# Both layer norms of an attention stage: applied on GpSimd by passes over 1024 columns, not on ScalarE tile by tile

## The chip, the cores and the metric

The kernel runs on one core of a Trainium2 chip. The metric is device time in microseconds of one execution, the median of several runs. A core has TensorE (matmuls, transposes), VectorE, ScalarE, GpSimd and SyncE, each with its own stream of instructions; they wait for each other by semaphores only. In the profile's rows they are PE (and PEld, its weight loads), DVE, ACT, POOL and SP.

## The reference

A chain of six blocks on 16 images of 128 channels and 32 x 32 pixels: two convolution blocks, then, on 1024 tokens an image, softmax attention, a mixture of experts, a decaying linear attention and a second mixture. The change lies in the attention block and in the norm ahead of the first mixture:

```python
def _ln_t(v, eps=1e-05):
    m = jnp.mean(v, axis=-1, keepdims=True)
    s = jnp.var(v, axis=-1, keepdims=True)
    return (v - m) / jnp.sqrt(s + eps)
...
t = t + _L2_attn_ref(_ln_t(t), L2_attn_Wq, L2_attn_Wk, L2_attn_Wv, L2_attn_Wo)
t = t + _L2_ffn_ref(_ln_t(t), L2_ffn_Wg, L2_ffn_bg, L2_ffn_W1, L2_ffn_b1, L2_ffn_W2, L2_ffn_b2)
```

The attention has 8 query heads and 2 key heads of 16 channels; its softmax is over 1024 keys. The mean and the variance of a norm are over a token's 128 channels.

## The kernel before, in words

The program is written engine by engine, without a scheduler: the order in each engine's stream is that of the code, and waits on semaphores are written out. Six stages follow each other; the change is in `attention_stage`, which runs from about 315 to 2720 us of the profile.

The tokens of all images stay in SBUF in `T` (tile `tokens`): 128 partitions, 1024 columns an image, which are 8 tiles of 128 tokens by 128 channels. Each engine calls `body(n)` for n from -1 to 16. One call does the 32 steps of image n and, between them, finishes image n - 1 (`finish`), prepares image n + 1 (`prepare`) and makes the norm of image n + 2 (`norm_ahead`). Images 3 to 12 run in a loop of two images a turn, the others are written out.

In a step TensorE makes four matmuls of scores into `ps_s` (L1197), from which ScalarE makes exponentials in two instructions (L1153, tile `probs`), and then 16 products with the values (L1212) of the step before. Between them it makes four matmuls for the row maxima into the two banks of `ps_m` (L1185), which VectorE reduces one by one (L920). A maxima matmul waits until the reduction two before it has freed its bank. One more PSUM bank, `ps_x`, is passed round for everything else: transposes, projections, output, gate logits.

When the maxima of half an image are complete, VectorE joins them (L1025), TensorE transposes them (L1264), and VectorE splits them into three bf16 parts with five small instructions, L1009 to L1020, of 32 partitions by 128 columns (`minus_maxima`, at steps 13 and 29). SyncE writes the parts out and back into the rows of `qs` (L756, L759).

There are two norms an image, k = 0 ahead of the attention and k = 1 ahead of the first mixture. Each has four parts. VectorE makes statistics (L893) and aggregates (L900, tile `mv`), at steps 10 and 11 for k = 1 of image n - 1 and at 26 and 27 for k = 0 of image n + 2. GpSimd makes from them the scales `rstd` and `shift` (`scales`, L814 to L820). ScalarE applies them (`normalise`, L1095): eight activations a norm, one a tile, with the tile's scale and shift as operands of one number a partition, four at step 13 or 29 and four at the next, each time ahead of that step's exponentials. TensorE transposes the rows `xn` (L1171): for k = 1 at steps 15 and 16 of the same image, for k = 0 at steps 0 and 1 of the next image's call.

GpSimd has more work in the stage: the third bf16 parts of the projections (L827), the counting of tokens by expert (L835, L838), the places in the experts' lists (L845 to L853), and the scatter of the normalised rows k = 1 to these lists by 16 indirect DMAs (L862), which stands behind the scales of k = 0 in its stream.

Of the kernel before, what the change touches and what calls it, by code (L numbers as in the profile page):

```python
# [61 lines left out]
def wait_apart(eng, s, value, passed):  # L62


    eng.wait_ge(s, value)
    eng.sem_inc(passed, 1)
# [474 lines left out]
MAX_FROM = 12  # L541
MAX_HALF = 16
MAX_PER_STEP = 2 * MAXES // MAX_HALF
STATS_AT, NORM_AT = 26, 29
STATS2_AT, NORM2_AT = 10, 13
GATE_AT = 20
SLOTS_AT = 25

# [7 lines left out]
def attention_stage(nc, T, route, slots_in, ident, dram):  # L556
# [3 lines left out]
    with ExitStack() as ctx:  # L560
# [65 lines left out]
        stats_done = [sem(f"b_stats_done{k}") for k in range(2)]  # L626
        mv_done = [sem(f"b_mv_done{k}") for k in range(2)]
        rstd_done = [sem(f"b_rstd_done{k}") for k in range(2)]
        xn_done = [sem(f"b_xn_done{k}") for k in range(2)]
        xn_used = [sem(f"b_xn_used{k}") for k in range(2)]  # L630
        x_ready = sem("b_x_ready")
# [157 lines left out]
        @block.gpsimd  # L789
        def _(pool):  # L790
            pool.memset(wo[:], 0.0).then_inc(wo_zero, 1)
            pool.memset(mhalf[:], -0.5).then_inc(const, 1)
            pool.memset(eps[:], EPS_T).then_inc(const, 1)
            pool.memset(zero[:], 0.0).then_inc(const, 1)
            pool.memset(vs[:], 1.0).then_inc(const, 1)
            pool.wait_ge(const, 4)
            pool.memset(ks[STACK:P, :, :], 1.0).then_inc(const, 1)
            pool.wait_ge(const, 5)
            pool.iota(iota[:], [[1, E]], base=0, channel_multiplier=0,
                      allow_small_or_imprecise_dtypes=True).then_inc(const, 1)  # L800
            pool.iota(route["base"][:], [[REGION, E]], base=0, channel_multiplier=0,
                      allow_small_or_imprecise_dtypes=True).then_inc(const, 1)
            pool.memset(ones[:], 1.0).then_inc(const, 1)
            pool.memset(taken[:], 0.0).then_inc(const, 1)
            pool.memset(earlier[:], 0.0).then_inc(const, 1)
            pool.wait_ge(const, 10)
            pool.affine_select(out=tri[:], in_=ones[:], compare_op=ALU.is_ge, fill=0.0, base=-1,
                               pattern=[[1, P]], channel_multiplier=-1).then_inc(const, 1)

            def scales(m, k):  # L810

                wait_apart(pool, mv_done[k], m + 1, passed)
                positive(pool, xn_done[k], TILES * m)
                nc.gpsimd.tensor_tensor(rstd[k][:], mv[k][:, :, 1], eps[:], ALU.add).then_inc(rstd_done[k], 1)  # L814
                pool.wait_ge(rstd_done[k], 4 * m + 1)
                nc.gpsimd.tensor_tensor(rstd[k][:], rstd[k][:], mhalf[:], ALU.pow).then_inc(rstd_done[k], 1)
                pool.wait_ge(rstd_done[k], 4 * m + 2)
                nc.gpsimd.tensor_tensor(shift[k][:], mv[k][:, :, 0], rstd[k][:], ALU.mult).then_inc(rstd_done[k], 1)
                pool.wait_ge(rstd_done[k], 4 * m + 3)
                nc.gpsimd.tensor_tensor(shift[k][:], zero[:], shift[k][:], ALU.subtract).then_inc(rstd_done[k], 1)  # L820

            def part_three(dst, rows, m, k, half):

                n = 4 * m + 2 * k + half
                cols = slice(half * HALF, half * HALF + HALF)
                wait_apart(pool, part2_done, n + 1, passed)
                nc.gpsimd.tensor_tensor(dst[:, 2, cols], rest[0:rows, half, :], dst[:, 1, cols],  # L827
                                        ALU.subtract).then_inc(part3_done, 1)

            def count_earlier(m):  # L830

                g0 = (TILES + 1) * m
                pool.wait_ge(hits_done, m + 1)
                positive(pool, rank_copied, m)
                nc.gpsimd.tensor_tensor(taken[:, 0:TILES], hit[:, 0], hit[:, 1], ALU.add).then_inc(prefix_step, 1)  # L835
                for j in range(TILES):
                    pool.wait_ge(prefix_step, g0 + j + 1)
                    nc.gpsimd.tensor_tensor(earlier[:, j + 1], earlier[:, j], taken[:, j], ALU.add  # L838
                                            ).then_inc(prefix_step, 1)

            def pick_places(m):

                pool.wait_ge(rank_copied, m + 1)
                positive(pool, picked_done, 4 * m)
                nc.gpsimd.tensor_tensor(  # L845
                    place[:], rank[:, 0:TILES],
                    route["base"][:].rearrange("p (a e) -> p a e", a=1).broadcast_to([P, TILES, E]),
                    ALU.add).then_inc(picked_done, 1)
                pool.wait_ge(picked_done, 4 * m + 1)
                positive(pool, slot_summed, m)  # L850
                for k in range(2):
                    nc.gpsimd.tensor_tensor(picked[:, k], place[:], hit[:, k], ALU.mult).then_inc(picked_done, 1)
                nc.gpsimd.tensor_tensor(route["base"][:], route["base"][:], rank[:, TILES], ALU.add  # L853
                                        ).then_inc(picked_done, 1)

            def scatter(m):

                pool.wait_ge(slot_done, m + 1)
                wait_apart(pool, xn_done[1], TILES * (m + 1), passed)
                for k in range(2):  # L860
                    for j in range(TILES):
                        nc.gpsimd.indirect_dma_start(  # L862
                            out=slots_in, out_offset=bass.IndirectOffsetOnAxis(
                                ap=slot[:, k * TILES + j:k * TILES + j + 1], axis=0),
                            in_=xn[1][:, j * P:(j + 1) * P], in_offset=None).then_inc(scattered, 16)

            def body(n, parity):
                finish, prepare, steps = parts_of(n)
                if isinstance(n, int) and n < 0:
                    scales(0, 0)  # L870
                if prepare:
                    for k, dst, rows in ((0, q_parts, P), (1, k_parts, KV * DK)):
                        for half in range(2):
                            part_three(dst, rows, n + 1, k, half)
                if finish:
                    scales(n - 1, 1)
                    count_earlier(n - 1)
                    pick_places(n - 1)
                if norm_ahead(n):
                    scales(n + 2, 0)  # L880
                if finish:
                    scatter(n - 1)

            pool.wait_ge(const, 11)
            images(pool, body)
            pool.wait_ge(scattered, 2 * TILES * 16 * IMAGES)

        @block.vector
        def _(dve):
            def statistics(m, k, half):  # L890
# [3 lines left out]
                if half == 0:  # L894
                    return
                last.then_inc(stats_done[k], 1)
                positive(dve, xn_done[k], TILES * m)
                wait_apart(dve, stats_done[k], m + 1, passed)
                for j in range(TILES):
                    last = nc.vector.bn_aggr(mv[k][:, j, :], stats[k][:, j, :])  # L900
# [180 lines left out]
        def _(act):  # L1081
# [2 lines left out]
                act.wait_ge(x_ready, u + 1)  # L1084
                nc.scalar.activation(dst, ps_x[:], ACT.Copy).then_inc(x_free, 1)

            def normalise(m, k, half):

                if half == 0:
                    act.wait_ge(rstd_done[k], 4 * m + 4)  # L1090
                    positive(act, xn_used[k], m)
                    if k:
                        positive(act, scattered, 2 * TILES * 16 * m)
                for j in range(half * TILES // 2, (half + 1) * TILES // 2):
                    nc.scalar.activation(xn[k][:, j * P:(j + 1) * P], T[:, ds(m * PX + j * P, P)], ACT.Identity,  # L1095
                                         scale=rstd[k][:, j:j + 1], bias=shift[k][:, j:j + 1],
                                         ).then_inc(xn_done[k], 1)

            def part_one(dst, rows, m, k, half, n, name, scale):
                act.wait_ge(x_ready, use(n, name) + 1)  # L1100
                positive(act, stacked, 192 * m)
# [31 lines left out]
            def body(n, parity):  # L1133
                finish, prepare, steps = parts_of(n)
                m = n + 1
                if isinstance(n, int) and n < 0:
                    normalise(0, 0, 0)
                    normalise(0, 0, 1)
                for s in range(STEPS):
                    for name in filled_at(n, s - 1):  # L1140
                        read_out(n, name, 1 - parity)
                    for at, there, image, k in ((NORM_AT, norm_ahead(n), n + 2, 0), (NORM2_AT, finish, n - 1, 1)):
                        if there and s in (at, at + 1):
                            normalise(image, k, s - at)
                    if s == FINISH_FILLS["logits"] + 2 and finish:
                        act.wait_ge(g_step, 7 * (n - 1) + 3)
                        nc.scalar.activation(expo[:], gap[:], ACT.Exp).then_inc(gap_exp, 1)
# [13 lines left out]
        def _(pe):  # L1161
# [2 lines left out]
                positive(pe, x_free, use(n, name))  # L1164

            def transposes(n, m, k, name, half):
                pe.wait_ge(xn_done[k], TILES * m + 4 * (half + 1))
                fill(n, name)
                for j in range(4):
                    c = half * HALF + j * P  # L1170
# [1919 lines left out]
```

## Time and profile before

| what | value |
|---|---|
| median of 3 runs | 5341.34 us (5337.74 to 5351.51) |
| profiled execution, own time | 5343.79 us |
| its span, first to last instruction | 5342.0 us |
| PE busy | 4279.9 us (80%) |
| DVE busy | 3406.8 us (64%) |
| ACT busy | 2109.6 us (39%) |
| POOL busy | 2023.3 us (38%) |
| mean granted TensorE clock | 0.902 |

Busy time is summed over all six stages, and matmuls overlap each other, so that a busy PE is not one at its peak. The idle time of an engine is counted ahead of the instruction that it waited with, and put down to the instruction that released it.

### The profile page before, as it was taken

What the parts mean: (1) busy time and instruction counts of PE and PEld (TensorE: products, weight loads), DVE (VectorE), ACT (ScalarE), POOL (GpSimd) and SP (SyncE); (2) the same over time, 40 slices, a digit from 0 to 9 for tenths busy, and PEclk for the clock granted to TensorE, in tenths of its full rate; (3) what the DMA queues carried; (4) which work ended last, traced back from release to release, by engine and by line L of the source; (5) the groups of instructions that cost most, each with busy time, mean ns of one, the idle gap of its engine ahead of it and who ended that gap; (6) DMA issues with size and microseconds to landing.
All of it is one profiled execution on the core that took longest, in us unless ns stands there. A gap on an engine that the chain in (4) does not pass through costs nothing. (4 is left out here: it accounts for less than half of the span.)

```text
span 5342.0 us, 79757 instructions
## 1 busy us (share of the span) xinstructions
PE 4279.9 (80%) x24362; PEld 2131.5 (40%) x24362; DVE 3406.8 (64%) x7618; ACT 2109.6 (39%) x3100; POOL 2023.3 (38%) x2141
## 2 busy tenths in 40 slices
PE   1448988888888888888737775388888887999999
PEld 0112333333233233333235554145445454666665
DVE  6838877777777777787434443656566555666665
ACT  1014555545445544555534443022222222333333
POOL 0300111211212212112133333377777773666665
PEclk9958999989898988999869998699999997999999
DMA  2951111111111011111022221000000000000000
GB/s 94 384 161 24 28 29 30 32 32 32 32 31 26 22 26 32 30 28 34 12 75 68 68 67 61 10 26 24 24 24 25 24 18 28 20 20 20 20 20 20
DMA packets 132999, 237.93 MB, mean 45 GB/s; under 512 B 27632, under 2 KB 32952, under 8 KB 132600
## 3 DMA queue, kind: packets, MB, share of 16 engines
q1 hardware_dynamic: 115736, 200.51, 13.9%
q0 software_dynamic: 16384, 33.59, 2.2%
q8 instruction: 162, 2.65, 0.2%
q14 instruction: 141, 1.16, 0.1%
q10 hardware_dynamic: 576, 0.02, 0.0%
HBM read 89.74 MB, written 144.31 MB: 44 GB/s over the span
## 5 line engine op out<-in xcount | busy, mean ns | idle before, releaser
L920 DVE TENSOR_REDUCE b_halfmax<-b_ps_m 128x1 f32<-128x512 f32 x2048 | 1344.1, 685 | 504.8 <-PE b_ps_m L1185 324.3
L1153 ACT ACTIVATE b_probs<-b_ps_s 128x1024 f32<-128x1024 f32 x1024 | 995.7, 1019 | 851.2 <-PE b_ps_s L1197 635.5
L1185 PE MATMUL b_ps_m<-b_ks,b_qs 96*128 96x512 bf16 x2048 | 845.8, 414 | 337.4 <-DVE b_halfmax L920 284.4
L1212 PE MATMUL b_ps_o<-b_probs,b_vs 128*32 128x256 f32 x8192 | 691.4, 416 | 8.5 <-ACT b_probs L1153 7.5
L1197 PE MATMUL b_ps_s<-b_qs,b_ks 99*128 99x512 bf16 x2048 | 648.2, 400 | 7.6 <-ACT b_probs L1153 4.8
L1894 POOL TENSOR_TENSOR e_act_lo<-e_act,e_act_hi 128x512 fp32r<-128x512 f32 x384 | 519.0, 1352 | 352.6 <-DVE e_act_hi L1823 352.6
L1185 PEld LDWEIGHTS b_ps_m<-b_ks,b_qs 96*128 96x128 bf16 x2048 | 204.4, 100 | 998.3 <-DVE b_halfmax L920 780.0
L2088 ACT ACTIVATE e_act<-e_ps_h,e_bias 128x512 f32<-128x512 f32 x384 | 263.8, 687 | 522.3 <-PE e_ps_h L2142 522.2
L1991 DVE TENSOR_TENSOR e_act<-e_act,e_ps_g 128x512 f32<-128x512 f32 x384 | 262.9, 685 | 294.4 <-ACT e_act L2088 287.3
L2517 POOL TENSOR_TENSOR d_q_wide<-d_raw,d_tab_q 128x512 f32<-128x512 f32 x256 | 319.3, 1266 | 48.9 <-ACT d_raw L2840 48.9
L814 POOL TENSOR_TENSOR b_rstd<-b_mv,b_eps 128x8 f32<-128x8 f32 x32 | 6.4, 200 | 815.4 <-DVE b_mv L900 815.4
L2947 PE MATMUL d_ps_s<-d_q_wide,d_k_chan 128*128 128x512 f32 x512 | 304.2, 678 | 4.2 <-POOL d_q_wide L2517 4.2
L1212 PEld LDWEIGHTS b_ps_o<-b_probs,b_vs 128*32 128x32 f32 x8192 | 173.5, 112 | 314.0 <-issue 253.8
L2678 DVE TENSOR_TENSOR d_inner<-d_ps_s,d_decay 128x512 f32<-128x512 f32 x256 | 175.1, 684 | 191.8 <-PE d_ps_s L2947 185.5
L1197 PEld LDWEIGHTS b_ps_s<-b_qs,b_ks 99*128 99x128 bf16 x2048 | 205.6, 102 | 216.0 <-issue 48.5
L862 POOL DMA_INDIRECT slots_in<-b_xn,b_slot x256 | 246.9, 964 | 102.2 <-issue 87.0
L2453 POOL DMA_INDIRECT d_y<-slots_out,d_slot_now x256 | 246.5, 963 | 86.3 <-issue 72.8
L1823 DVE CAST e_act_hi<-e_act 128x512 fp32r<-128x512 f32 x384 | 196.6, 512 | 0.0
L1515 DVE SCALAR_TENSOR_TENSOR c_act<-c_ps_h,c_bias,c_half_way 128x512 f32<-128x512 f32 x142 | 106.6, 751 | 134.5 <-ACT c_half_way L1567 132.7
L2152 PE MATMUL e_ps_y<-e_act_hi,e_w_hi 128*128 128x512 f32 x384 | 191.6, 499 | 1.0 <-POOL e_act_lo L1894 1.0
L2132 PE MATMUL e_ps_g<-e_g_rows,e_spread 24*128 24x512 f32 x384 | 190.4, 496 | 0.1
L835 POOL TENSOR_TENSOR b_taken<-b_hit 128x64 bf16<-128x64 f32 x16 | 5.1, 318 | 486.3 <-DVE b_hit L982 486.3
(432 smaller groups left out, 7444.7 us busy)
## 6 DMA issues: line engine op xcount, KB each, us to landing
slots_out<-nothing SPq DMA_DIRECT2D x17, 4096.0 KB, 29.9
b_qs<-b_q_parts SPq DMA_DIRECT2D x96, 256.0 KB, 9.2
c_xin<-slots_in SPq DMA_DIRECT2D x71, 256.0 KB, 2.6
slots_out<-c_y_out SPq DMA_DIRECT2D x71, 256.0 KB, 2.0
b_q_parts<-b_qparts SPq DMA_DIRECT2D x16, 768.0 KB, 3.6
a_x<-in_x_dram SPq DMA_DIRECT2D x8, 1024.0 KB, 10.1
normalised_t<-d_xT SPq DMA_DIRECT2D x16, 512.0 KB
e_xb<-normalised_t SPq DMA_DIRECT2D x32, 256.0 KB, 2.9
```

The source lines that it names most:

```text
L862: nc.gpsimd.indirect_dma_start(out=slots_in, out_offset=bass.IndirectOffsetOnAxis(ap=slot[:, k * TILES + j:k * TILES + j + 1], axis=0), in ...
L920: nc.vector.tensor_reduce(half_max[:, kv, u // 2, u % 2:u % 2 + 1], ps_m[:, u % 2, :], AX.X, ALU.max).then_inc(m_free, 1)
L1153: nc.scalar.activation(probs[:, s % 2, pair * 2 * HALF:(pair + 1) * 2 * HALF], ps_s[:, pair, :], ACT.Exp).then_inc(exp_done, 1)
L1185: nc.tensor.matmul(ps_m[:, u % 2, :], qs[0:STACK, buffer, h * PX + qt * P:h * PX + qt * P + P], ks[0:STACK, buffer, kv * PX + half * HALF: ...
L1197: last = nc.tensor.matmul(ps_s[:, pair, j * HALF:(j + 1) * HALF], ks[0:rows, parity, kv * PX + tt * P:kv * PX + tt * P + P], qs[0:rows, pa ...
L1212: last = nc.tensor.matmul(ps_o[32 * j:32 * j + 32, cols], vs[:, parity, tt, g // 2, :], probs[:, s % 2, j * HALF:(j + 1) * HALF][:, cols], ...
L1894: nc.gpsimd.tensor_tensor(act_lo[:, u % ring_a], act_buf[:, u % RING], act_hi[:, u % ring_a], ALU.subtract).then_inc(lo_done, 1)
L1991: nc.vector.tensor_tensor(act_buf[:, u % RING], act_buf[:, u % RING], ps_g[:, (u // units_of_gate) % 2], ALU.mult).then_inc(weighed, 1)
L2088: nc.scalar.activation(act_buf[:, u % RING], ps_h[:, u % ring_h, 0], ACT.Gelu, bias=bias[:, bias_column(u, 0)]).then_inc(a_ready, 1)
L2453: nc.gpsimd.indirect_dma_start(out=y[:, k, j], out_offset=None, in_=slots_out, in_offset=bass.IndirectOffsetOnAxis(ap=slot_now[:, i:i + 1] ...
L2517: nc.gpsimd.tensor_tensor(q_wide[:, k, c].rearrange("p (j l) -> p j l", j=GH), raw[:, 1:2, c * P:(c + 1) * P].broadcast_to([P, GH, P]), ta ...
L2947: mm(ps_s[:, c % 2], k_chan[:, a % 2, c * P:(c + 1) * P], q_wide[:, a % 2, c], start=True, stop=True).then_inc(s_ready, 1)
```

## The change

ScalarE's `normalise` goes, and GpSimd gets one, called right behind `scales`. It multiplies all 1024 columns of an image by the scales in one pass, waits for it, and adds the shifts in two passes of 512 columns, in place; the scale of a token is spread over its tile's 128 columns by an access pattern with step 0. `xn_done` now counts two halves a norm, not eight tiles, and the waits on it (VectorE's, TensorE's, the scatter's) count the same way. PSUM, the transposes and their steps are untouched.

```diff
+            def normalise(m, k):
+
+                positive(pool, xn_used[k], m)
+                if k:
+                    positive(pool, scattered, 2 * TILES * 16 * m)
+                def by_tile(x):
+                    return x.rearrange("p (t a) -> p t a", a=1).broadcast_to([P, x.shape[1], P])
+
+                rows = xn[k][:].rearrange("p (t c) -> p t c", c=P)
+                pool.wait_ge(rstd_done[k], 4 * m + 4)
+                nc.gpsimd.tensor_tensor(rows, T[:, ds(m * PX, PX)].rearrange("p (t c) -> p t c", c=P),
+                                        by_tile(rstd[k][:]), ALU.mult).then_inc(scaled[k], 1)
+                pool.wait_ge(scaled[k], m + 1)
+                for half in range(2):
+                    tiles = slice(half * TILES // 2, (half + 1) * TILES // 2)
+                    nc.gpsimd.tensor_tensor(rows[:, tiles], rows[:, tiles], by_tile(shift[k][:, tiles]), ALU.add
+                                            ).then_inc(xn_done[k], 1)
...
                 if finish:
                     scales(n - 1, 1)
+                    normalise(n - 1, 1)
                     count_earlier(n - 1)
                     pick_places(n - 1)
                 if norm_ahead(n):
                     scales(n + 2, 0)
+                    normalise(n + 2, 0)
                 if finish:
                     scatter(n - 1)
...
-            def normalise(m, k, half):
-
-                if half == 0:
-                    act.wait_ge(rstd_done[k], 4 * m + 4)
-                    positive(act, xn_used[k], m)
-                    if k:
-                        positive(act, scattered, 2 * TILES * 16 * m)
-                for j in range(half * TILES // 2, (half + 1) * TILES // 2):
-                    nc.scalar.activation(xn[k][:, j * P:(j + 1) * P], T[:, ds(m * PX + j * P, P)], ACT.Identity,
-                                         scale=rstd[k][:, j:j + 1], bias=shift[k][:, j:j + 1],
-                                         ).then_inc(xn_done[k], 1)
...
             def transposes(n, m, k, name, half):
-                pe.wait_ge(xn_done[k], TILES * m + 4 * (half + 1))
+                pe.wait_ge(xn_done[k], 2 * m + half + 1)
```

GpSimd's stream in the call for n = 1, from the norm k = 1 of image 0 to the scatter, before (line, operation, output and inputs, shape, count):

```order
L814 TENSOR_TENSOR b_rstd<-b_mv,b_eps 128x8
L816 TENSOR_TENSOR b_rstd<-b_rstd,b_mhalf 128x8
L818 TENSOR_TENSOR b_shift<-b_mv,b_rstd 128x8
L820 TENSOR_TENSOR b_shift<-b_zero,b_shift 128x8
L835 TENSOR_TENSOR b_taken<-b_hit 128x64
...
L820 TENSOR_TENSOR b_shift<-b_zero,b_shift 128x8
L862 DMA slots_in<-b_xn,b_slot 139264x128 x16
```

The same place now:

```order
L821 TENSOR_TENSOR b_shift<-b_zero,b_shift 128x8
L833 TENSOR_TENSOR b_xn<-tokens,b_rstd 128x1024
L838 TENSOR_TENSOR b_xn<-b_xn,b_shift 128x512 x2
L854 TENSOR_TENSOR b_taken<-b_hit 128x64
...
L821 TENSOR_TENSOR b_shift<-b_zero,b_shift 128x8
L833 TENSOR_TENSOR b_xn<-tokens,b_rstd 128x1024
L838 TENSOR_TENSOR b_xn<-b_xn,b_shift 128x512 x2
L881 DMA slots_in<-b_xn,b_slot 139264x128 x16
```

Three passes stand behind each group of scales, and the scatter stands behind those of k = 0. ScalarE's stream in the call for n = 1, from step 7 to the transposed rows read at step 16, before:

```order
L1153 ACTIVATE b_probs<-b_ps_s 128x1024 x12
L1095 ACTIVATE b_xn<-tokens,b_shift,b_rstd 128x128 x4
L1153 ACTIVATE b_probs<-b_ps_s 128x1024 x2
L1095 ACTIVATE b_xn<-tokens,b_shift,b_rstd 128x128 x4
L1153 ACTIVATE b_probs<-b_ps_s 128x1024 x4
L1085 ACTIVATE b_xT<-b_ps_x 128x512
```

And now:

```order
L1157 ACTIVATE b_probs<-b_ps_s 128x1024 x18
L1107 ACTIVATE b_xT<-b_ps_x 128x512
```

The two groups of four activations are gone, and the exponentials of these steps follow one another. VectorE's and SyncE's streams keep their order.

## Rows read from the trace of the kernel before

**Rows 1.** Page, part 5: busy us, mean ns | idle before, its ender.
```profile
L920 DVE TENSOR_REDUCE b_halfmax<-b_ps_m 128x1 f32<-128x512 f32 x2048 | 1344.1, 685 | 504.8 <-PE b_ps_m L1185 324.3
L1153 ACT ACTIVATE b_probs<-b_ps_s 128x1024 f32<-128x1024 f32 x1024 | 995.7, 1019 | 851.2 <-PE b_ps_s L1197 635.5
```

**Rows 2.** Waits, 900 to 2300 us: total us, times, longest.
```profile
PEld b_ps_m L1185 <- DVE b_halfmax L920: 495.9, 717, 13.4
...
PEld b_ps_o L1212 <- ACT b_probs L1153: 29.3, 84, 0.8
```

**Rows 3.** Timeline around step 13: start us, us, engine, line, [idle before].
```profile
1309.30 0.64 DVE L900 BATCH_NORM_AGGREGATE b_mv<-b_stats 128x2 f32<-128x6 f32 x8
...
1312.43 0.20 POOL L820 TENSOR_TENSOR b_shift<-b_zero,b_shift 128x8 f32<-128x8 f32 x1
...
1312.84 1.65 ACT L1095 ACTIVATE b_xn<-tokens,b_shift,b_rstd 128x128 f32 x4 [1.80 <-POOL b_shift L820]
...
1314.40 1.91 ACT L1153 ACTIVATE b_probs<-b_ps_s 128x1024 f32<-128x1024 f32 x2
...
1314.98 0.22 DVE L1016 CAST b_mparts<-b_mrest 32x128 bf16<-32x128 f32 x1
...
1315.23 0.28 DVE L1018 TENSOR_TENSOR b_mrest<-b_mrest,b_mparts 32x128 f32<-32x128 f32 x1
1315.55 0.21 DVE L1020 CAST b_mparts<-b_mrest 32x128 bf16<-32x128 f32 x1
1315.69 3.15 DVE L920 TENSOR_REDUCE b_halfmax<-b_ps_m 128x1 f32<-128x512 f32 x5
...
1316.42 0.39 PE L1185 MATMUL b_ps_m<-b_ks,b_qs 96*128 96x512 bf16 x1 [0.70 <-DVE b_halfmax L920]
...
1316.65 0.60 PE L1197 MATMUL b_ps_s<-b_qs,b_ks 99*128 99x512 bf16 x2
...
1322.59 0.66 PE L1171 MATMUL b_ps_x<-ident,b_xn 128*128 128x128 f32 x4
```

**Rows 4.** Groups by line with shapes kept apart, GpSimd: busy us, mean ns.
```profile
L1894 POOL TENSOR_TENSOR e_act_lo<-e_act,e_act_hi 128x512 fp32r<-128x512 f32 x384 | 519.0, 1352 | 352.6 <-DVE e_act_hi L1823 352.6
L2517 POOL TENSOR_TENSOR d_q_wide<-d_raw,d_tab_q 128x512 f32<-128x512 f32 x256 | 319.3, 1266 | 48.9 <-ACT d_raw L2840 48.9
...
L845 POOL TENSOR_TENSOR b_place<-b_rank,route_base 128x64 f32<-128x64 f32 x16 | 5.1, 319 | 63.2 <-ACT b_rank L1116 63.2
```

**Rows 5.** Single lines on VectorE: min/median/max ns, first and last start.
```profile
L2756 DVE TENSOR_SCALAR d_y<-d_y,d_weight_now x128: 270/274/5922, 3403.9 to 4358.4; 128x128 f32<-128x128 f32 x128
...
L1823 DVE CAST e_act_hi<-e_act x384: 406/420/1023, 4498.8 to 5332.8; 128x512 fp32r<-128x512 f32 x192
```

**Rows 6.** The timeline in a later stage, 3890 to 3904 us, VectorE and GpSimd.
```profile
3895.06 1.28 POOL L2511 TENSOR_TENSOR d_k_chan<-d_raw,d_tab_k 128x512 f32<-128x512 f32 x1
...
3896.58 7.29 DVE L2756 TENSOR_SCALAR d_y<-d_y,d_weight_now 128x128 f32<-128x128 f32 x8 [3.59 <-DMA d_y<-slots_out,d_slot_now]
...
3898.73 3.69 POOL L2517 TENSOR_TENSOR d_q_wide<-d_raw,d_tab_q 128x512 f32<-128x512 f32 x3
```

**Rows 7.** Timeline at an image's end: the scatter and what follows.
```profile
1231.29 1.06 POOL L862 DMA_INDIRECT slots_in<-b_xn,b_slot  x1 [0.64 <-issue]
...
1250.33 0.96 POOL L862 DMA_INDIRECT slots_in<-b_xn,b_slot  x1 [0.30 <-issue]
...
1254.19 1.94 ACT L1153 ACTIVATE b_probs<-b_ps_s 128x1024 f32<-128x1024 f32 x2 [13.94 <-remote]
```

**Rows 8.** The timeline at the start of the stage.
```profile
321.82 3.18 ACT L1095 ACTIVATE b_xn<-tokens,b_shift,b_rstd 128x128 f32<-128x128 f32 x8 [32.44 <-POOL b_shift L820]
...
323.61 1.09 PE L1171 MATMUL b_ps_x<-ident,b_xn 128*128 128x128 f32 x4 [35.01 <-ACT b_xn L1095]
```

**Rows 9.** Stretches of 4 us: busy of each engine (count), PEclk, DMA share, GB/s.
```profile
1336.00:1340.00 4.00, 3.44 (x15) 0.99 (x15) 2.77 (x5) 1.40 (x2) 0.00 (x0) 0.50 0.00 0
...
1364.00:1368.00 4.00, 2.62 (x22) 0.91 (x23) 3.79 (x9) 1.26 (x2) 0.00 (x0) 1.00 0.01 4
```

More of the change, by code:

```diff
@@ L543 @@
 MAX_PER_STEP = 2 * MAXES // MAX_HALF
-STATS_AT, NORM_AT = 26, 29
-STATS2_AT, NORM2_AT = 10, 13
+STATS_AT = 26
+STATS2_AT = 10
 GATE_AT = 20
@@ L628, in attention_stage @@
         rstd_done = [sem(f"b_rstd_done{k}") for k in range(2)]
+        scaled = [sem(f"b_scaled{k}") for k in range(2)]
         xn_done = [sem(f"b_xn_done{k}") for k in range(2)]
@@ L812, in scales @@
                 wait_apart(pool, mv_done[k], m + 1, passed)
-                positive(pool, xn_done[k], TILES * m)
+                positive(pool, xn_done[k], 2 * m)
                 nc.gpsimd.tensor_tensor(rstd[k][:], mv[k][:, :, 1], eps[:], ALU.add).then_inc(rstd_done[k], 1)
@@ L858, in scatter @@
                 pool.wait_ge(slot_done, m + 1)
-                wait_apart(pool, xn_done[1], TILES * (m + 1), passed)
+                wait_apart(pool, xn_done[1], 2 * (m + 1), passed)
                 for k in range(2):
@@ L870, in body @@
                     scales(0, 0)
+                    normalise(0, 0)
                 if prepare:
@@ L896, in statistics @@
                 last.then_inc(stats_done[k], 1)
-                positive(dve, xn_done[k], TILES * m)
+                positive(dve, xn_done[k], 2 * m)
                 wait_apart(dve, stats_done[k], m + 1, passed)
@@ L1135, in body @@
                 m = n + 1
-                if isinstance(n, int) and n < 0:
-                    normalise(0, 0, 0)
-                    normalise(0, 0, 1)
                 for s in range(STEPS):
@@ L1141, in body @@
                         read_out(n, name, 1 - parity)
-                    for at, there, image, k in ((NORM_AT, norm_ahead(n), n + 2, 0), (NORM2_AT, finish, n - 1, 1)):
-                        if there and s in (at, at + 1):
-                            normalise(image, k, s - at)
                     if s == FINISH_FILLS["logits"] + 2 and finish:
```

## The prediction

> **What bounds the kernel now.** I read the costliest groups first. In the attention stage the two long rows are VectorE's reductions of the score maxima (L920, 1344.1 us busy) and ScalarE's exponentials (L1153, 995.7 us busy, but 851.2 us idle ahead of them, most of it for TensorE) [rows 1]. ScalarE, from which the change takes work, has time to spare. Then the view of waits over ten images: TensorE's maxima matmuls (L1185) waited 495.9 us for the reductions, while the products that need exponentials (L1212) waited for ScalarE only 29.3 us in 84 waits, none over 0.8 us [rows 2]. So the stage runs at the pace of VectorE and TensorE, which hand two PSUM banks to and fro (a maxima matmul waits until a reduction has freed its bank), and ScalarE follows.
>
> Then the timeline at the two places where an image's rows are normalised. The reader should see in [rows 3] what runs beside what. VectorE ends the aggregates at 1309.94 (L900). GpSimd makes the scales and ends at 1312.63 (L820). ScalarE starts at 1312.84 and applies the norm in two halves (L1095). Meanwhile VectorE works on the rows of maxima: a cast (L1016, 1314.98), a subtraction of one SBUF tile from another (L1018, 1315.23) and a second cast (L1020, to 1315.76). Five reductions follow at once, and TensorE at 1316.42 has waited 0.70 us for one of them. VectorE is what ends last here: whatever holds those three small instructions holds TensorE.
>
> **What goes from ScalarE.** 256 activations of about 0.41 us each in a train (1.65 us for four), 104.8 us in all. I credit nothing for it. In [rows 3] the exponentials of step 13 start at 1314.40 behind the first half of the norm; the first of the two ends about 1315.4, and the next scores at 1316.65 come after the matmul of 1316.42, which waited for VectorE. The bound on the other side is a rival below.
>
> **What comes to GpSimd.** Per norm one pass over 1024 columns and two over 512. Neither 1024 columns nor a scale spread over a tile's 128 columns at this size stands in the trace. From below: L845 has a spread operand too, 64 columns, 319 ns; 512 columns take 1266 ns; that is 2.11 ns a column, and 1024 columns take 2.35 us. From above, two passes of the slower group, 2.70 us [rows 4]. I take 2.35, since the slope is drawn through an operation with a spread operand. The halves take 1.27 each. With about 0.1 us (an estimate; VectorE hands over in 0.03 between L1016 and L1018) ahead of the first pass and the same ahead of the second, the norm ends about 5.1 us after the scales.
>
> Is it late for its reader? Counted from 1312.63 the first half is there at about 1316.5 and the second at 1317.8; the transposes that read them start at 1322.59 and one step later [rows 3]. That is 6 us to spare. The norm of the image after next, at step 29, is read only in the next image. So no consumer waits inside the image loop.
>
> **What the passes hold up.** Some VectorE instructions stand still while GpSimd runs a pass. L2756, a scaling of 128 columns from SBUF to SBUF, takes 274 ns in the median and 5922 ns at worst; the cast L1823 takes 420 ns, and 1023 at worst [rows 5]. The worst case shows how: GpSimd runs passes from 3895.06 to 3902.4 without a gap, and eight instructions of L2756 issued at 3896.58 end at 3903.9, when they need some 2.2 us alone; VectorE was not let in between the passes [rows 6]. Both read and write SBUF only, and so do L1016, L1018 and L1020: two casts and an operation with two inputs there. The reductions read PSUM, which no row shows GpSimd use, and I take them as not held.
>
> Their place now. The long pass runs from about 1312.73 to 1315.08, so L1016 (1314.98) waits a tenth. GpSimd must wait for its own pass before the adds, and in this gap VectorE's cast slips in. The first add starts about 1315.3. L1018 finds it running and, since the second add follows without a wait, stands until about 1317.85. Then 0.28 and 0.21 us with hand-overs: the chain ends about 1318.45 in place of 1315.76, 2.7 us later. If no gap lets L1016 in, all three run after the adds, and the end is the same within 0.1. TensorE already waits there, so the 2.7 us go into the image's time; afterwards it and VectorE work in turn as before, with nothing that would give it back.
>
> How often: of the 32 norms, 29 have L1016 begin between 2.0 and 2.4 us after the scales' end, all within the passes. Without it are the first norm and the two last. 29 x 2.7 = 78 us.
>
> **What moves.** At step 29 the sixteen indirect DMAs of the scatter (L862) stand behind the passes on GpSimd, so they start 5.1 us later. Today they are issued from 1231.29 to 1251.3, and in that time TensorE almost stops; the exponentials go on only at 1254.19, after 13.94 us without work [rows 7]. The profile does not say why (the wait has no releaser in it), but every image's scatter has such a gap. I take its length as unchanged: it starts 5.1 us later, TensorE uses 2.4 of these for work and loses 2.7 to VectorE as above. SyncE's transfers of the maxima rows follow L1020 and are 2.7 us later, as is their reader.
>
> **The two ends.** At the stage's start the first transposes follow the first half after 1.79 us (321.82 to 323.61); with two passes ahead of them it is 3.8, so 2.0 us more [rows 8]. The last norm has the same chain of scale, norm, transpose exposed: 2.0 again.
>
> **Sum.** 78 + 4 = 82 us. The profiled execution took 5343.8 us (span 5342.0, 1.8 us around it), 2.5 above the median of three runs; 5343.8 + 82 - 2.5 gives 5423 us.
>
> **Rivals.**
>
> 1. *As worked out* (chance 0.50): 5423. The bounds of the long pass add up to 0.35 us a norm, 10 us.
> 2. *VectorE gets in after the first add* (0.14). L1018 and L1020 both run between the adds: each chain loses about 1.4 us, 29 x 1.4 + 4 = 45, 5386 us. For it: L1823's worst case, 1023 ns, lost 0.6 us, less than a pass [rows 5]. Against it: [rows 6], eight instructions held through the whole train. The Trainium skill, page "SBUF — State Buffer", section "SBUF: two separate sides", says that whichever of the two starts first holds the shared port pair for the whole instruction while the other waits. By that rule one pass is the most that a waiting instruction loses, and the result is this rival's; [rows 6] shows more.
> 3. *TensorE's clock falls after the longer wait* (0.14). It has stretches at the lower level (0.50 of 2.4 GHz at 1336 to 1340), but 2.62 busy microseconds of 4 left it at 1.00 at 1364 [rows 9]. If 15 of the image-loop waits bring one such stretch of 4 us, in which half the work is lost, 15 x 2 = 30 us more: 5453.
> 4. *The scatter sets the pace* (0.07). If TensorE gains nothing from the scatter's later start, the 13 images with both cost 5.1 in place of 2.7 there: 31 us more, 5454.
> 5. *Nothing is held* (0.10). The casts work on 32 partitions, and no row shows such an instruction beside a pass; or the lag is made up in the steps where VectorE waits. Only the ends remain: 5345.
> 6. *Faster* (0.05). ScalarE's exponentials at steps 13, 14, 29 and 30 no longer stand behind the norm; the first set could start 0.9 us earlier (scores are ready about 1313.5, not 1314.40). It decides if the products, not the maxima, are what TensorE stops for there, and if nothing is held: 30 x 0.9 less the ends, 5318. Against it: 29.3 us of such waits in ten images, everywhere together [rows 2].
>
> **Numbers.** 5423 us. The range 5365 to 5465 holds rivals 1 to 4 with their bounds and leaves out 5 and 6, 0.15. A measurement of this kernel tells about 0.3% (16 us) from no change: slower 0.85, within 0.3% 0.10, faster 0.05.
>
> **What would show it.** The chain L1016 to L1020 should stretch from 0.78 us to over 3 at 29 norms, with the adds beside it; the long pass should take 2.35 us; L1185 after it should wait some 3 us for VectorE in place of 0.70; ScalarE should be busy 105 us less; the transposes of x2 should wait for no norm; the gap in the scatter should keep its 14 us. I am wrong if L1018 and L1020 keep their 0.28 and 0.21 us beside the adds, if the gap in the scatter changes its length when it is moved, or if an image of the loop grows by something other than 5.4 us.

## The result, and the profile after

The changed kernel takes 5396.4 us in the median of six runs (5390.7 to 5400.9); the kernel before, on the same chip, takes 5339.5 (5337.4 to 5351.5). The ratio is 1.0102, with a 95% interval of 1.0089 to 1.0115: slower by about 57 us. The profiled execution has a span of 5392.4 us, 50.4 more than that of before, and the same mean granted clock of TensorE, 0.902.

The costliest groups of the changed kernel, as in [rows 1]; columns as there:

```profile
L942 DVE TENSOR_REDUCE b_halfmax<-b_ps_m 128x1 f32<-128x512 f32 x2048 | 1346.7, 685 | 454.0 <-PE b_ps_m L1189 353.3
L1157 ACT ACTIVATE b_probs<-b_ps_s 128x1024 f32<-128x1024 f32 x1024 | 999.0, 1021 | 1077.8 <-PE b_ps_s L1201 808.1
```

ScalarE was relieved, and one sees what became of it: the exponentials' idle time rose from 851 to 1078 us, mostly waiting for scores. An engine that follows got more time to wait in.

The timeline at the same norm as [rows 3], step 13 of the same image. Columns: start us, duration, engine, line, operation, [idle time before it].

```profile
1340.71 0.20 POOL L821 TENSOR_TENSOR b_shift<-b_zero,b_shift 128x8 f32<-128x8 f32 x1
...
1341.11 1.90 POOL L833 TENSOR_TENSOR b_xn<-tokens,b_rstd 128x1024 f32<-128x1024 f32 x1 [0.19 <-POOL b_shift L821]
...
1343.08 2.03 POOL L838 TENSOR_TENSOR b_xn<-b_xn,b_shift 128x512 f32<-128x512 f32 x2
1343.26 0.93 DVE L1038 CAST b_mparts<-b_mrest 32x128 bf16<-32x128 f32 x1
...
1344.23 1.03 DVE L1040 TENSOR_TENSOR b_mrest<-b_mrest,b_mparts 32x128 f32<-32x128 f32 x1
1345.29 0.21 DVE L1042 CAST b_mparts<-b_mrest 32x128 bf16<-32x128 f32 x1
1345.43 1.87 DVE L942 TENSOR_REDUCE b_halfmax<-b_ps_m 128x1 f32<-128x512 f32 x3
...
1346.16 0.39 PE L1189 MATMUL b_ps_m<-b_ks,b_qs 96*128 96x512 bf16 x1 [2.16 <-DVE b_halfmax L942]
...
1346.39 0.92 PE L1201 MATMUL b_ps_s<-b_qs,b_ks 99*128 99x512 bf16 x2
```

L1038, L1040 and L1042 are the lines L1016, L1018 and L1020 of before. The first cast starts inside the first add and is held to that add's end, 0.93 us in place of 0.22. The subtraction is held through the second add, 1.03 in place of 0.28. The last cast is free. Counted from the end of L821 (L820 before) the chain ends 4.6 us later, where it was 3.1: 1.5 us lost. The maxima matmul waits 2.16 us instead of 0.70. The scores behind it take 0.92 us for two where they took 0.60: TensorE's clock has fallen, as the stretches below show.

Minimum, median and maximum in ns over all instructions of a line, first and last start:

```profile
L833 POOL TENSOR_TENSOR b_xn<-tokens,b_rstd x32: 1894/1897/1899, 322.5 to 2731.9; 128x1024 f32<-128x1024 f32 x32
L838 POOL TENSOR_TENSOR b_xn<-b_xn,b_shift x64: 1036/1038/1086, 324.5 to 2734.9; 128x512 f32<-128x512 f32 x64
L1038 DVE CAST b_mparts<-b_mrest x32: 215/936/1010, 415.2 to 2660.0; 32x128 bf16<-32x128 f32 x32
L1040 DVE TENSOR_TENSOR b_mrest<-b_mrest,b_mparts x32: 279/1028/1029, 415.4 to 2660.2; 32x128 f32<-32x128 f32 x32
```

The medians of L1038 and L1040 are held values, so the place above is the rule: two instructions each lose one add, at 29 of 32 norms (at the first of them, the subtraction and the last cast). Now the clock, in stretches of 4 us behind the norm above (length, then busy us and count of PE, PEld, DVE, ACT and POOL, then PEclk, 1.00 for the level of 2.4 GHz and 0.50 for that of 1.2, DMA share and GB/s):

```profile
1340.00:1344.00 4.00, 4.00 (x34) 1.27 (x33) 3.33 (x7) 1.94 (x2) 3.58 (x5) 1.00 0.02 4
1344.00:1348.00 4.00, 1.84 (x6) 0.72 (x7) 3.46 (x7) 0.58 (x1) 1.11 (x2) 0.82 0.04 8
1348.00:1352.00 4.00, 4.00 (x26) 1.06 (x24) 2.57 (x5) 1.68 (x3) 0.00 (x0) 0.76 0.03 6
...
1364.00:1368.00 4.00, 2.47 (x22) 0.68 (x20) 3.78 (x30) 2.15 (x3) 0.00 (x0) 1.00 0.01 2
```

and the kernel before in the same image, some steps later, the two stretches beside that of [rows 9]:

```profile
1332.00:1336.00 4.00, 4.00 (x26) 1.07 (x25) 3.43 (x29) 2.15 (x3) 0.00 (x0) 0.68 0.00 0
...
1340.00:1344.00 4.00, 4.00 (x23) 1.02 (x23) 2.07 (x3) 0.65 (x1) 0.00 (x0) 0.54 0.00 0
```

The kernel before has its low stretch behind step 16, the changed one right behind the hold; around its step 17 (1364) the clock stays up. In this image steps 12 to 16 lose 3.1 us and steps 16 to 28 give 3.2 back.

A table of where the 50 us lie, from the start of each step's products after, less the same before, summed over 16 images:

| stretch | us |
|---|---|
| start of the stage | +2.6 |
| steps 0 to 12 | +3.7 |
| steps 12 to 16, images 1 to 14 | +46.9 |
| steps 12 to 16, image 15 | -4.9 |
| steps 16 to 28 | -10.4 |
| step 28 to the next image | +12.6 |

### The profile page after: what moved, and what is told of

It reads as the page before. It is cut to its first block and busy times, and to the rows that moved or that the text cites. A ratio compares the mean times of both kernels' runs of the same rounds, so it can differ in the third digit from the quotient of the medians.

```text
span 5392.4 us, 79407 instructions
## 1 busy us (share of the span) xinstructions
PE 4296.3 (80%) x24362; PEld 2135.7 (40%) x24362; DVE 3451.3 (64%) x7618; ACT 2017.2 (37%) x2844; POOL 2151.0 (40%) x2237
```

## The experiments

Ratios are to the kernel before, on the same chip. The theory: three VectorE instructions on SBUF are held by GpSimd's passes, one pass each, TensorE waits for them and its clock falls on top. The rivals: the later scatter, the longer way from scales to transposes, and ScalarE.

**One step apart.** Statistics earlier, so that the passes are over before the chain; and the same move in the kernel before (the edit of the changed kernel on the left, that of the kernel before on the right).

```
-STATS_AT = 26          -STATS_AT, NORM_AT = 26, 29
+STATS_AT = 25          +STATS_AT, NORM_AT = 25, 28
-STATS2_AT = 10         -STATS2_AT, NORM2_AT = 10, 13
+STATS2_AT = 9          +STATS2_AT, NORM2_AT = 9, 12
```

> The changed kernel with the row statistics one step earlier at both places (steps 25 and 9 for 26 and 10), so that GpSimd's passes end before VectorE comes to the casts and the subtraction of the maxima rows; nothing else is changed. Theory 1 (those three small VectorE instructions are held by the passes, and TensorE waits for them): the chain takes its 0.8 us again, its start is no longer beside a pass, the wait of the maxima matmul behind it is back at about 0.7 us, and the time falls by most of the 57 us, to 5335 to 5355 us, ratio to the kernel before 0.999 to 1.003. Rival 2 (the scatter's later start): the scatter comes one step, 4 to 5 us, earlier as well, so this kernel alone can't tell it from theory 1; the two runs with one norm each do. Rival 3 (the norm itself is late for its readers, or GpSimd's queue is longer): the passes are as long as before, so 5380 us or more remain.

> Control for the run before it: the kernel before with the same move (statistics at steps 25 and 9, the norm on ScalarE at 28 and 12). If the move itself is worth nothing, 5330 to 5350 us, ratio 0.998 to 1.002. If the move alone gains (the scatter starts a step earlier, the statistics meet fewer reductions) it shows here, and what the run before it gains beyond this is the hold alone.

Measured: 5366.8 us, 1.0051 (1.0033 to 1.0069), and for the control 5374.7, 1.0055 (1.0037 to 1.0073). The control shows that the move itself costs some 30 us, which I had not expected. Its trace shows where: steps 0 to 12 take 25.0 us longer than in the kernel before, summed over the images, with 70 us more at the lower level of TensorE's clock. What brings the clock down there stays open. Against its control the norm on GpSimd now costs nothing that the time shows. The time expected, 5335 to 5355, was missed for that reason. The first of the two (the changed kernel) was profiled in an execution 20 us below its median, so only the chain is read from it (timeline, the norm of image 5):

```profile
1309.48 2.04 POOL L838 TENSOR_TENSOR b_xn<-b_xn,b_shift 128x512 f32<-128x512 f32 x2
```
```profile
1312.64 0.22 DVE L1038 CAST b_mparts<-b_mrest 32x128 bf16<-32x128 f32 x1
1312.89 0.28 DVE L1040 TENSOR_TENSOR b_mrest<-b_mrest,b_mparts 32x128 f32<-32x128 f32 x1
```

The adds end at 1311.52, the cast comes at 1312.64 and takes 0.22 us.

**One norm each.** Only the norm of step 13 on GpSimd, then only that of step 29; the other is left on ScalarE (the lines that put it back there are not shown).

```
 def normalise(m, k):        # GpSimd
+    if k != ON_POOL:
+        return
```

> Only the second norm (that of the image before, at step 13) is on GpSimd; the first (step 29) is on ScalarE as in the kernel before. Theory 1: this is where the image loop loses (the product times of the changed kernel are 42 us later over steps 12 to 16 of the 16 images), so 35 to 50 us of the 57 remain: 5375 to 5390 us, ratio 1.007 to 1.009. Rival 2 (the scatter's later start at step 29 is what costs): the scatter is not behind a pass here, so no more than 10 us are lost, 5340 to 5350. Rival 3 (length of the pipeline from scales to transposes): the two norms cost alike, 28 us, 5368.

> The reverse: only the first norm (step 29) is on GpSimd, the second is on ScalarE. Theory 1: the chain at step 29 is held by 1.5 us as well, but TensorE stands still a little later for the scatter anyway, so little of it counts: 5 to 18 us, 5345 to 5357 us, ratio 1.001 to 1.003. Rival 2 (the scatter's later start): most of the loss is here, 40 us or more, 5380 us or more. Rival 3: half of it, 5368.

Measured: 5374.3 us, 1.0056 (1.0033 to 1.0078) with step 13 alone; 5351.3, 1.0019 (1.0009 to 1.0030) with step 29 alone. That is 34 and 11 us: most of the loss is at step 13, where the scatter isn't. The rival of the later scatter falls as the main cause, and so does that of equal shares. The two do not add up to the whole: in the profiled executions the last products of the stage come 18 us later than before with step 13 alone, 5 with step 29 alone, and 51 with both. The first of these executions is 28.7 us longer than that of before, so 11 us of its loss lie behind these products, 9 of them behind the stage's last scatter, in code that the change leaves alone; why stays open. The first run shows more. Over steps 12 to 16 the images 1 to 14 lose 1.5 us (five of them), 3 (six) or 4.5 (three), with the same hold in each. Stretches of 4 us of this kernel, of an image that loses 4.5 and of one that loses 1.5, the chain ending at the start of the first row of each:

```profile
1181.00:1185.00 4.00, 3.67 (x15) 1.14 (x15) 2.72 (x5) 1.91 (x2) 0.00 (x0) 0.51 0.05 12
1185.00:1189.00 4.00, 4.00 (x24) 1.01 (x16) 2.12 (x4) 0.79 (x2) 0.00 (x0) 0.64 0.00 0
...
1329.00:1333.00 4.00, 3.75 (x27) 1.37 (x28) 3.60 (x7) 1.94 (x2) 0.00 (x0) 1.00 0.06 14
1333.00:1337.00 4.00, 4.00 (x31) 1.68 (x30) 3.12 (x6) 2.69 (x4) 0.00 (x0) 1.00 0.00 0
```

From PEclk one works out the time at the lower level: (0.49 + 0.36) x 4 x 2 = 6.8 us in the first image, none in the second. Summed that way over steps 12 to 16, the fourteen images have 0, 3.4 or 6.8 us of it, and they are just those that lose 1.5, 3 and 4.5. So the hold alone costs 1.5 us, and each 3.4 us at the lower level another 1.5.

**Passes that nothing reads.** The kernel before, ScalarE making every norm, and the three passes beside it into a tile of their own.

```
+ rows = spare[:].rearrange("p (t c) -> p t c", c=P)
  ... the same three passes, behind scales(m, k) ...
```

> The kernel before, in which ScalarE still makes every norm, with the same three passes on GpSimd beside it, into a tile that nothing reads. Theory 1 (the passes hold three VectorE instructions, and the scatter behind them starts later): the whole loss is here without anything taken from ScalarE, and since ScalarE is not relieved in the last image (about 5 us there), it is a little larger: 5395 to 5410 us, ratio 1.010 to 1.013. Rival (what costs is that the norm comes later to its readers, at the ends or in the loop): nothing reads these passes, so 5340 to 5350 us.

Measured: 5408.0 us, 1.0122 (1.0103 to 1.0140). The median cast and subtraction are held as in the changed kernel:

```profile
L1038 DVE CAST b_mparts<-b_mrest x32: 214/947/1020, 415.1 to 2666.5; 32x128 bf16<-32x128 f32 x32
...
L1040 DVE TENSOR_TENSOR b_mrest<-b_mrest,b_mparts x32: 280/1028/1029, 415.4 to 2666.8; 32x128 f32<-32x128 f32 x32
```

The loss is the presence of the passes, not the norm's reader; with this the rival of the longer way to the transposes falls. The last image, which gains 4.9 us over steps 12 to 16 in the changed kernel, gains 0.1 here: that gain came with ScalarE's relief. In the kernel before and here these steps have 3.4 us at the lower level of the clock, in the changed kernel none, so by the price above some 1.5 of the 4.9 us (an estimate) are the clock's.

**Four adds for two.**

```
-for half in range(2):
-    tiles = slice(half * TILES // 2, (half + 1) * TILES // 2)
+for part in range(4):
+    tiles = slice(part * TILES // 4, (part + 1) * TILES // 4)
```

> The changed kernel with each norm's two adds over 512 columns cut into four over 256 columns; all four stand behind the one long pass without a wait between them. Theory 1 (each VectorE instruction that meets the train waits for one pass and gets in ahead of the next): a pass of 256 columns takes about 0.6 us, so the three instructions of the chain lose 0.3 to 0.4 us each instead of 0.7, the chain ends about 0.5 us earlier than with halves, and the wait behind it may stay short enough to leave TensorE's clock alone: 5360 to 5385 us. Rival (VectorE is held until the train is through): the train is 0.2 us longer than with halves, so the chain ends 5 us after the scales, and the time is 5396 us or more.

Measured: 5383.3 us, 1.0078 (1.0061 to 1.0095), 13 us less than with halves. The timeline, the same norm:

```profile
1340.24 2.38 POOL L838 TENSOR_TENSOR b_xn<-b_xn,b_shift 128x256 f32<-128x256 f32 x4
```
```profile
1340.41 0.51 DVE L1038 CAST b_mparts<-b_mrest 32x128 bf16<-32x128 f32 x1
1340.96 0.60 DVE L1040 TENSOR_TENSOR b_mrest<-b_mrest,b_mparts 32x128 f32<-32x128 f32 x1
1341.60 0.52 DVE L1042 CAST b_mparts<-b_mrest 32x128 bf16<-32x128 f32 x1
```

A pass of 256 columns takes 0.61 us. Three instructions are each held for one, and the chain is through at 1342.12, before the train ends at 1342.62. VectorE is let in between passes that have no wait between them. I had thought that the shorter wait might leave the clock alone; it mostly did not. Over steps 12 to 16 four of the images 1 to 14 lose 0.8 to 1.0 us with none of it at the lower level, and ten lose 2.4 to 2.6 with 3.4 us there: the hold is smaller, the price of the clock the same 1.5 us.

**Behind the chain.** At step 13 GpSimd waits until VectorE has written the last part of the maxima rows; once with both norms on GpSimd, once with that of step 29 on ScalarE.

```
+if k and not (isinstance(m, int) and m + 1 >= IMAGES):
+    pool.wait_ge(mp_step, 10 * m + 20)
```

> The changed kernel; GpSimd waits at the second norm (step 13) until VectorE has finished the chain of the maxima rows, and starts its passes then. The norm at step 29 is left beside its chain. The passes at step 13 end some 7.4 us after the scales, and their first reader comes 10 us after them. Theory 1: the 0.2, 0.3 and 0.2 us of the chain are back at step 13, and what the norm at step 13 costs goes: what is left is about the 11 us of the run with the first norm alone, less about 5 us in the last image where ScalarE is relieved: 5340 to 5355 us, ratio 1.000 to 1.003. Rival (the cost is the presence of 4 us of GpSimd passes among the maxima, wherever they start): 5380 us or more.

> Only the second norm is on GpSimd, and it waits for the end of the chain as in the run before this one; the first norm is on ScalarE as in the kernel before. Theory 1: no VectorE instruction meets a pass and the scatter is not behind one; what is left is ScalarE's relief, worth about 5 us in the last image and little elsewhere: 5325 to 5342 us, ratio 0.997 to 1.000. If ScalarE's relief were worth something in the loop (0.9 us at each of 15 norms at step 13), 5320 to 5327. Rival (passes cost wherever they start): 5365 us or more.

Measured: 5358.4 us, 1.0031 (1.0020 to 1.0041), and 5340.3, 0.9996 (0.9987 to 1.0005). The first is 38 us below the changed kernel by a wait of one line, and 3 us outside what I gave. The second shows passes that meet no chain to be free. It also bounds ScalarE's relief at step 13: in the trace 4.9 us in the last image, and too little elsewhere for the time to show it.

**Why was the train let through?** [rows 6] had shown a VectorE instruction held through a whole train, and the runs so far one held for a pass. Either the form of the instruction or the operands of the passes could make the difference. Four adds again, with an instruction of L2756's form ahead of the chain at step 29; in the second run the adds' spread operand is a whole tile of zeros as well, so that this kernel leaves out the norm's shift.

```
+if kv == 0:
+    nc.vector.tensor_scalar(probe[:], ident[:], mhalf[:, 0:1], None, ALU.mult)
...
-                        by_tile(shift[k][:, tiles]), ALU.add)
+                        full[...][:, tiles], ALU.add)
```

> The kernel with four adds over 256 columns, with one more VectorE instruction, which nothing reads, ahead of the three SBUF instructions of the chain at step 29 only: a scaling of 128 columns on 128 partitions from SBUF to SBUF, the form of L2756, which stood for 5922 ns in the kernel before. Theory 1a (every VectorE instruction on SBUF gets in after one pass): it starts inside the first add, is held for that pass alone, 0.5 to 0.6 us, and the cast behind it is held for the next, 0.5 to 0.6. Rival 1b (this form is held through the whole train, the casts are not): it lasts some 2.5 us, to the end of the fourth add, and the casts behind it take 0.2, 0.3 and 0.2 us. The time is that of the kernel with quarters, 5383 us, give or take 15.

> As the run before it, and the second operand of the four adds is a whole tile of 1024 columns (of zeros, so that the shift of the norm is left out) in place of one column spread over 128. Two questions. The price of a pass: with a spread operand 256 columns take about 0.61 us and 512 take 1.04; if a full second operand costs more to read, 256 columns take some 0.68 to 0.75 us here; if not, 0.61 again. The hold: theory 1a, as with spread operands, each VectorE instruction gets in after one pass, at step 13 (cast first) as at step 29 (scaling first). Rival 1c (it is the passes' operands that make a train hold VectorE to its end): at both steps the first SBUF instruction lasts some 2.5 us, to the end of the fourth add, and those behind it are free.

Timeline of the first (L1042 is the added instruction), at step 29:

```profile
1106.04 2.37 POOL L840 TENSOR_TENSOR b_xn<-b_xn,b_shift 128x256 f32<-128x256 f32 x4
```
```profile
1106.19 0.54 DVE L1042 TENSOR_SCALAR b_probe<-ident,b_mhalf 128x128 f32<-128x128 f32 x1
1106.66 0.64 DVE L1043 CAST b_mparts<-b_mrest 32x128 bf16<-32x128 f32 x1
```

and of the second (there it is L1044):

```profile
1110.16 2.82 POOL L842 TENSOR_TENSOR b_xn<-b_xn,b_full 128x256 f32<-128x256 f32 x4
```
```profile
1110.32 0.66 DVE L1044 TENSOR_SCALAR b_probe<-ident,b_mhalf 128x128 f32<-128x128 f32 x1
1110.90 0.75 DVE L1045 CAST b_mparts<-b_mrest 32x128 bf16<-32x128 f32 x1
```

One pass each in both: neither the form of the instruction nor the operands of the passes, as tried here, make a train hold VectorE to its end. The second run also settles the price: 256 columns with a whole second operand take 726 ns in the median, with a spread one 613. The times, one run each, were 5386.8 and 5393.6 us.

**Step 29 and the scatter.** First, GpSimd waits for the chain at step 29 too. Then, in place of that, the sixteen DMAs stand ahead of the norm.

```
+if not k and not (isinstance(m, int) and m == 0):
+    pool.wait_ge(mp_step, 10 * m - 5)
```
```
+if finish:
+    scatter(n - 1)
 if norm_ahead(n):
     scales(n + 2, 0)
     normalise(n + 2, 0)
-if finish:
-    scatter(n - 1)
```

> Both norms on GpSimd, and at both places GpSimd waits for the end of VectorE's chain, at step 29 too. No VectorE instruction meets a pass; the scatter at step 29, which stands behind the norm, starts another 3 us later, 8 us later than in the kernel before. If what is left in the run with only step 13 mended (5358 us) is the hold at step 29, 5335 to 5348 us here. If it is the scatter's later start, it stays or grows: 5358 to 5375 us.

> The second norm waits for the end of the chain as before, and the scatter's sixteen DMAs stand ahead of the first norm on GpSimd: they start when their rows are known, some steps before step 29, and the norm's passes come behind them, after the chain. Neither a hold nor a later scatter is left. If the gap that goes with the scatter keeps its length wherever it starts, 5330 to 5345 us; if its length hangs on the step in which it starts, the time can go either way by 15 images times 2 to 4 us, 5285 to 5400, and the exponentials' gaps show it. Rival: the norm for the image after next comes too late for the next image's first transposes, which then wait for GpSimd: over 5360 us.

Measured: 5324.8 us, 0.9979 (0.9966 to 0.9991), and 5311.0, 0.9949 (0.9932 to 0.9965). Both beat the kernel before, the second by 28 us. Of the first I had expected 5335 to 5348 if the hold at step 29 was what was left. It comes out lower, and lower than the kernel with that norm on ScalarE (5340). The second lies below the 5330 to 5345 that I gave for a gap of unchanged length. In the first no chain is held any more, in the second six of those at step 29 still are (minimum, median and maximum of the subtraction in the first and in the second):

```profile
L1044 DVE TENSOR_TENSOR b_mrest<-b_mrest,b_mparts x32: 278/280/280, 415.7 to 2589.0; 32x128 f32<-32x128 f32 x32
```
```profile
L1042 DVE TENSOR_TENSOR b_mrest<-b_mrest,b_mparts x32: 280/280/1033, 416.1 to 2580.7; 32x128 f32<-32x128 f32 x32
```

Counted from the first products of its image, the scatter starts at 112.0 us in the median of the first thirteen before, at 124.3 in the first run and at 98.9 in the second. Both kernels also take ScalarE's work at step 29 away, and no run moves the scatter alone. That its place is what gains is therefore argued and not shown. ScalarE's waits around one scatter, in the changed kernel, in the first and in the second:

```profile
1416.35 1.02 ACT L1157 ACTIVATE b_probs<-b_ps_s 128x1024 f32<-128x1024 f32 x1 [3.95 <-remote]
...
1430.70 2.18 ACT L1157 ACTIVATE b_probs<-b_ps_s 128x1024 f32<-128x1024 f32 x2 [10.64 <-remote]
```
```profile
1391.00 1.02 ACT L1161 ACTIVATE b_probs<-b_ps_s 128x1024 f32<-128x1024 f32 x1 [7.85 <-remote]
```
```profile
1363.37 1.94 ACT L1159 ACTIVATE b_probs<-b_ps_s 128x1024 f32<-128x1024 f32 x2 [4.37 <-PE b_ps_s L1203]
1380.44 1.94 ACT L1159 ACTIVATE b_probs<-b_ps_s 128x1024 f32<-128x1024 f32 x2 [15.13 <-remote]
```

The long gap stays in the second (15.13 us), yet the images are shorter: from image 3 to image 13 it is on average 143.1 us from one to the next in the first and 143.5 in the second, in place of 146.0 before and 148.9 after the change. By the starts of the products, summed over the images, step 28 to the next image takes 110 us less than before in the first and steps 0 to 12 take 99 more; in the second it takes 213 less, and steps 16 to 28 take 184 more. So what the gap costs depends on the steps in which it lies, as far as these two kernels show it. Why TensorE stops while the scatter is issued stays open.

## Why the prediction was right and where it failed

*What bounds the kernel* held: the loss came through the wait of the maxima matmuls for VectorE, while ScalarE, with its 105 us gone, gave the loop nothing that the time shows at step 13; its relief at step 29 was not tried by itself. "I credit nothing" failed in one place, the last image, where no maxima are left for VectorE and 4.9 us came back, some of it through the clock.

*The price of the passes* was too high: 1.90 us for 1024 columns and 1.04 for 512, where I took 2.35 and 1.27. The upper point of the slope in [rows 4], L2517, has a whole second operand (only L845 has a spread one), and the run with whole operands shows that this is what makes them dearer (726 ns for 256 columns against 613). The norm ended 4.2 us after the scales, not 5.1.

*Late for its reader*: as worked out, no. The transposes waited for GpSimd only at the two ends. There the first one came 1.3 us later at the start and 1.5 at the end, for the 2.0 that I took, by the same error.

*What the passes hold up*: the chain and the 29 norms were right, and the step that failed is the size, "VectorE was not let in between the passes". It was, after each add: the cast and the subtraction each lost one pass, the last cast none, and the hold is 1.5 us, not 2.7. The chain took 2.25 us, not over 3, and the maxima matmul waited 2.16, not some 3. This is the hold of rival 2. Beside that rival stood the Trainium skill, page "SBUF — State Buffer", section "SBUF: two separate sides": whichever starts first, a GpSimd instruction that reads SBUF or a VectorE instruction that needs the ports shared with GpSimd (in a two-port mode, or with two SBUF inputs), has them for its whole instruction. The chain agrees in every experiment here: 0.93 and 1.03 us behind passes of 1.04, 0.5 to 0.6 behind passes of 0.61. The trains of L2756 that stand for 5.75 to 5.92 us do not. I set the rival behind [rows 6], one worst case. The profile held the other side too. Of the sixteen trains of L2756 in the kernel before, twelve have their first instruction held for 5.75 to 5.92 us. In three others the first three or four instructions are free and each of the rest takes 1.3 us, one pass at a time; one train is not held at all. I read the maximum and not the spread.

*"So the 2.7 us go into the image's time, with nothing that would give it back"* failed in both directions. At step 13 the wait lets TensorE's clock fall, which is rival 3: of the 46.9 us that images 1 to 14 lose there, 14 x 1.5 = 21 are the hold and 26 the clock. Later, steps 16 to 28 give 10.4 back, with 24 us less at the lower level than before. It is tempting to say that the low stretch has only moved forward, but with the norm of step 29 alone on GpSimd, where nothing is held at step 13, the same steps give 12.6 back with 36 us less at that level. So the early stretch is not needed for it, and what brings it stays open. I had put the clock aside as less likely because one lighter stretch in [rows 9] was left at 1.00.

*What moves*: the scatter did start later, but its gap did not keep its length. The 13.9 us of [rows 7] became shorter waits and a long one of 10.6 to 17.1 in images 1 to 13 (4.09, 3.95, 1.66 and 10.64 in the image shown), and step 28 to the next image costs 12.6 us over all images, where 15 x 2.7 = 40 were in the sum. An image of the loop grew by 2.8 us, from 146.0 to 148.9, where the prediction had named anything other than 5.4 as a sign of being wrong.

*The sum*: 82 us forecast, 57 measured, in the sense and by the mechanism forecast. The hold was taken 1.8 times too long; the clock, left out at step 13, made up for much of it; the steps after 16 and step 29 took some away. That the total came as near as it did is in part luck: these errors met.

## What to carry to other kernels

Before moving work to GpSimd, look for what VectorE does on SBUF beside the new place, and whether TensorE waits for it: each such instruction can lose up to a whole pass (L2756 stood through five), so short passes, or a wait that puts the passes behind the chain, cost less than long ones beside it. Price a hold by the spread of all such cases in the trace, not by the worst. And a wait that TensorE gets anew is to be priced twice, by itself and with the stretch at the lower clock that may follow.

## What the runs showed of the hardware that was not expected

The same hold of 1.5 us cost 1.5, 3 or 4.5 us, by 0, 3.4 or 6.8 us at the lower level of TensorE's clock. GpSimd's passes are cheaper with an operand of one column spread over 128: 613 ns in place of 726 for 256 columns. The whole-train hold of L2756, 5.9 us behind five passes in a row, was made again by neither the instruction's form nor the passes' operands; what makes it stays open. And the kernel whose sixteen indirect DMAs start 13 us earlier in an image, with both norms on GpSimd, was 28 us faster than the kernel before, where step 13 on GpSimd behind its chain changed nothing (0.9996); how much of it is the place of the DMAs is not shown.
